# A decoder layer with reciprocals turned by VectorE and DMA, inputs loaded by channel, and Wo as high and low parts

### Which function is being tuned?

```python
x = layernorm(x + proj(softmax(mask(rope(q) @ rope(k).T / 4)) @ v))      # 16 heads of 16
q, k, v = x @ Wq + bq, ctx @ Wk + bk, ctx @ Wv + bv                      # 16 heads of 64
logits = q @ k.T / 8 + causal + slopes[h] * (i - j)
x = layernorm(x + (softmax(logits) @ v).concat() @ Wo + bo)
s = maximum(max(abs(x), -1), 1e-6) / 127
x = layernorm(x + (clip(round(x / s), -128, 127) @ Wf.T) * s * wf_scale + bf)
```

### What was edited?

The softmax reciprocals are no longer spread by GpSimd and turned by TensorE. VectorE transposes them in blocks of 32, the sync queue stores them in DRAM (four transfers a group) and loads them back, each row broadcast over the partitions of its head (eight transfers for the self-attention group, two for each of the four cross-attention groups). The division is at a fixed step (`DIVIDED`). The inputs x and the context are also given transposed; GpSimd splits them into high and low parts, where TensorE had turned them and ScalarE and VectorE had split them. The divided cross-attention values are split by GpSimd too, and Wo is split in the setup, so the Wo product is three products of parts in place of one in float32. The query weights are scaled by head in the setup, so that one position table serves all heads. The sync queue's order in a body is shown in the diff.

```diff
-    (0, "q0", -1), (1, "q1", -1), (3, "m3", -2), (4, "k2", -1), (8, "o2", -2), (9, "xT", 1), (11, "q2", -1),
-    (12, "qq", 1), (13, "q3", -1), (14, "kk", 1), (15, "k3", -1), (16, "v2", -1), (17, "xqT", -2), (19, "n1", 0),
-    (19, "vv", 1), (20, "v3", -1), (21, "ffn", -2), (21, "ctxT", 0), (23, "o1", 0), (24, "m0", -1), (24, "k0", 0),
-    (25, "k1", 0), (27, "m1", -1), (27, "v0", 0), (28, "v1", 0), (29, "x1T", 0), (30, "m2", -1),
+    (0, "q0", -1), (1, "q1", -1), (4, "k2", -1), (9, "o2", -2), (11, "q2", -1), (12, "qq", 1),
+    (13, "q3", -1), (14, "kk", 1), (15, "k3", -1), (16, "v2", -1), (18, "xqT", -2), (19, "vv", 1), (20, "v3", -1),
+    (21, "ffn", -2), (23, "o1", 0), (24, "k0", 0), (25, "k1", 0), (27, "v0", 0), (28, "v1", 0),
+    (29, "x1T", 0),
 ]
-GROUP_TURNED = {"n1": 8, "m0": 16, "m1": 20, "m2": 24, "m3": -4}
+SPLIT_STEPS = {28: 16, 30: 20, 2: -8, 5: -4}
+DIVIDED = {21: 8, 25: 16, 29: 20, 1: -8, 5: -4}
...
-        y2T = sb("y2T", [P, H // 2, T])
-
-        w1 = alibi[:, 0:6].rearrange("p (k n) t -> p k (n t)", k=KC)
-        w1r = alibi[:, 6:10].rearrange("p (k n) t -> p k (n t)", k=KC)
-        rope = alibi[:, 10:12]
-        rope_t = y2T[:, 0:4].rearrange("p (k n) t -> p k (n t)", k=KC)
-        rel, mask2 = y2T[:, 4], y2T[:, 5]
+        y2T_hl = [sb(f"y2T_{n}", [P, H // 2, T], f32r) for n in "hl"]
...
+            def store_recip(i, first):
+
+                if not head_of(i, first):
+                    return
+                o, k, heads = out_parity(first), kind_of(first), group_heads(first)
+                sp.wait_ge(recip_turned, out_use(i, first)[0] + 1)
+                rows = recip_dram[o].rearrange("h (q b r) -> b (h q) r", q=QT, r=32)
+                for m in range(4):
+                    sp.dma_start(rows[m, 0:2 * heads], recip_t[32 * m:32 * m + 2 * heads, o]).then_inc(recip_stored[k], 16)
+
+            def spread_recip(i, first):
+
+                if not head_of(i, first):
+                    return
+                o, k, heads = out_parity(first), kind_of(first), group_heads(first)
+                sp.wait_ge(recip_stored[k], 64 * groups_done(i, first))
+                wait(sp, y2_split, 2 * splits_done(i, first))
+                rows = recip_dram[o].rearrange("(a e) t -> a (e t)", e=2)
+                parts_of = P // (heads // 2)
+                for m in range(heads // 2):
+                    sp.dma_start(recip[m * parts_of:(m + 1) * parts_of, o], rows[m].partition_broadcast(parts_of)
+                                 ).then_inc(recip_loaded[k and 1 + o], 16)
+
+            def store_parts(i, n):
+
+                b = i + 1
+                wait_alone(sp, parts_ready, PARTS * b + 3 * n + 3)
+                if there(i):
+                    wait_alone(sp, stacks_loaded, 16 * SLOTS * 2 * b)
+                sp.dma_start(parts_dram[n].rearrange("l c p t -> p (l c) t"),
+                             parts[:, n].rearrange("p l c t -> p (l c) t")).then_inc(parts_stored[n], 16)
+
+            def load_stack(i, n):
+
+                b = i + 1
+                st, order = ((q_st, Q_PARTS), (k_st, K_PARTS))[n]
+                wait_alone(sp, parts_stored[n], 16 * b + 16)
+
+                if there(i):
+                    sp.wait_ge(scores_ready, head_of(i, H - 1)[3] + 1)
+                for s in range(SLOTS):
+                    sp.dma_start(
+                        st[s * D1:(s + 1) * D1],
+                        parts_dram[n, order[s]].rearrange("c (h d) t -> d (c h) t", d=D1),
+                    ).then_inc(stacks_loaded, 16)
+
             def body(i):
+                store_recip(i, -4)
...
+                spread_recip(i, -4)
+                store_recip(i, 8)
+                spread_recip(i, 8)
                 if there(i + 1):
-
-                    b = i + 1
-                    for n in range(2):
-                        wait_alone(sp, parts_ready, PARTS * b + 3 * n + 3)
-                        if there(i):
-                            wait_alone(sp, stacks_loaded, 16 * SLOTS * 2 * b)
-                        sp.dma_start(parts_dram[n].rearrange("l c p t -> p (l c) t"),
-                                     parts[:, n].rearrange("p l c t -> p (l c) t")).then_inc(parts_stored[n], 16)
-                    for n, (st, order) in enumerate(((q_st, Q_PARTS), (k_st, K_PARTS))):
-                        wait_alone(sp, parts_stored[n], 16 * b + 16)
-
-                        if there(i):
-                            sp.wait_ge(scores_ready, head_of(i, H - 1)[3] + 1)
-                        for s in range(SLOTS):
-                            sp.dma_start(
-                                st[s * D1:(s + 1) * D1],
-                                parts_dram[n, order[s]].rearrange("c (h d) t -> d (c h) t", d=D1),
-                            ).then_inc(stacks_loaded, 16)
+                    store_parts(i, 0)
+                    store_parts(i, 1)
+                store_recip(i, 16)
+                spread_recip(i, 16)
+                if there(i + 1):
+                    load_stack(i, 0)
+                store_recip(i, 20)
+                spread_recip(i, 20)
+                if there(i + 1):
+                    load_stack(i, 1)
                 if there(i - 2):
                     sp.wait_ge(ln_steps[2], LN_VECTOR * (i - 2) + LN_VECTOR)
                     sp.dma_start(tiles(out[i - 2]), y_out[:]).then_inc(out_stored, 16)
+                store_recip(i, 24)
+                spread_recip(i, 24)
...
-            def spread(i, first):
-
-                heads = 16 if first % STEPS < H else 4
-                use, _, _ = out_use(i, first)
-                o = out_parity(first)
-                wait_alone(pool, recip_h_ready, use + 1)
-                if not isinstance(use, int) or use > 1:
-                    wait_alone(pool, out_taken, use if heads == 16 else use - 1)
-                nc.gpsimd.tensor_copy(
-                    recip[:, o].rearrange("p (a d) -> p a d", a=2 * heads),
-                    recip_h[:, o, 0:2 * heads].unsqueeze(2).to_broadcast([P, 2 * heads, H * H // heads]),
-                ).then_inc(recip_ready, 1)
+            def split(halves, raw, loaded, steps, b):
+
+                wait_alone(pool, loaded, 16 * b + 16)
+                nc.gpsimd.tensor_copy(halves[0][:], raw[:]).then_inc(steps, 1)
+                wait_alone(pool, steps, 2 * b + 1)
+                nc.gpsimd.tensor_tensor(halves[1][:], raw[:], halves[0][:].bitcast(f32), ALU.subtract
+                                        ).then_inc(steps, 1)
+
+            split(xT_hl, xT_raw, xT_loaded, xT_split, 0)
+
+            def split_values(i, first):
+
+                if not head_of(i, first):
+                    return
+                o, use, n = out_parity(first), out_use(i, first)[0], 2 * (groups_done(i, first) - 1)
+                p = (first % STEPS - H) // 2
+                pool.wait_ge(out_taken, use + 1)
+                if p == 0 and there(i - 2):
+                    wait_done(pool, i, "o2")
+                y = recip[:, o].rearrange("p (k t) -> p k t", k=2)
+                nc.gpsimd.tensor_copy(y2T_hl[0][:, p:p + 2], y).then_inc(y2_split, 1)
+                pool.wait_ge(y2_split, n + 1)
+                nc.gpsimd.tensor_tensor(y2T_hl[1][:, p:p + 2], y, y2T_hl[0][:, p:p + 2].bitcast(f32), ALU.subtract
+                                        ).then_inc(y2_split, 1)
...
+                    if there(i) and t == 22:
+
+                        if there(i - 1):
+                            wait_done(pool, i, "v3")
+                            wait_done(pool, i, "k3")
+                        split(cT_hl, cT_raw, cT_loaded, cT_split, i)
+                    if there(i + 2) and t == 24:
+
+                        wait_done(pool, i, "vv")
+                        split(xT_hl, xT_raw, xT_loaded, xT_split, i + 2)
...
-                elif what in GROUP_TURNED:
-                    act.wait_ge(full, before + 1)
-                    nc.scalar.copy(recip[:, out_parity(GROUP_TURNED[what])], pb[:]).then_inc(taken, 1)
...
+                    of_head = wq_raw[:, :, h * D2:(h + 1) * D2]
+                    nc.vector.tensor_scalar(of_head, of_head, float(q_scales[h]), None, ALU.mult).then_inc(setup_dve, 1)
+                nc.vector.tensor_tensor(bq_c[:], bq_c[:], q_scale[:], ALU.mult).then_inc(setup_dve, 1)
...
-                        in1=(mask1 if kind == 1 else alibi[:, h])[:, T - (hi - lo):T],
-                        scale=-0.25 if kind == 1 else -0.125, scalar=BIG, op0=ALU.add, op1=ALU.min,
+                        in1=(mask1 if kind == 1 else rel_mask)[:, T - (hi - lo):T],
+                        scale=-0.25 if kind == 1 else -slopes[h], scalar=BIG, op0=ALU.add, op1=ALU.min,
...
+                    dve.wait_ge(recip_h_ready, use + 1)
+                    nc.vector.transpose(recip_t[:, o], recip_h[:, o]).then_inc(recip_turned, 1)
+
+            def divide_values(i, first):
+
+                o, k = out_parity(first), kind_of(first)
+                size = 16 if k == 0 else 4
```

(157 more changed lines are left out.)

76 lines of the change are left out of this document (32 added, 44 removed).

### What did one profiled run look like?

How to read it: one execution, slowest core, us unless ns; L and a number is a source line. 1 busy time by engine, 2 the same in 40 slices (tenths; PEclk the granted TensorE clock), 3 DMA queues, 4 the chain that set the end, 5 groups by cost and what they waited for, 6 DMA issues and landing times.

```text
span 1128.8 us, 27198 instructions
## 1 busy us (share of the span) xinstructions
PE 1056.8 (94%) x8920; PEld 876.2 (78%) x8920; DVE 825.3 (73%) x3306; ACT 760.3 (67%) x2712; POOL 227.9 (20%) x294
## 2 busy tenths in 40 slices
PE   3479999999999999999999999999999999999983
PEld 2367788887878888887888888787888888787762
DVE  4545678778777878777777877877787787778483
ACT  3457767776766768676776777677677767667360
POOL 2030203131120313121130313113031311301111
PEclk9799999999999999999999999999999999999997
DMA  8761706225070703407060430607052250700000
GB/s 256 89 78 27 104 2 74 41 44 71 2 113 2 85 29 54 61 15 100 2 85 29 65 50 28 86 2 103 11 75 40 41 73 1 104 2 1 11 10 10
DMA packets 95482, 58.65 MB, mean 52 GB/s; under 512 B 5872, under 2 KB 94192, under 8 KB 95344
## 3 DMA queue, kind: packets, MB, share of 16 engines
q1 hardware_dynamic: 94912, 56.92, 33.5%
q10 hardware_dynamic: 432, 0.01, 0.0%
HBM read 40.13 MB, written 16.78 MB: 50 GB/s over the span
## 4 chain that ended last, share of the span: by engine, by line
PE 88%; DVE 6%; ACT 2%; DMA 1%; issue 1%; SPq 1%; POOL 0%; DVEq 0%; POOLq 0%; ACTq 0%
PE proj_bank L868 20%; PE probsT_bank L1002 15%; PE out_bank L1034 12%; PE proj_bank L876 10%; PE proj_bank L966 10%; PE score_bank L991 9%; PE proj_bank L922 4%; PE proj_bank L883 3%; PE score_bank L984 3%; DVE probsT L771 2%; DVE masked L733 1%; PE proj_bank L860 1%; DMA k_st<-parts_dram 1%; ACT probs L583 1%; SPq L400 0%
## 5 line engine op out<-in xcount | busy, mean ns | idle before, releaser
L583 ACT ACTIVATE probs<-masked,neg_max 128x128 f32<-128x128 f32 (+1 forms) x1024 | 457.3, 452 | 249.1 <-DVE neg_max L733 247.3
L771 DVE COPY probsT<-probsT_bank 128x384 f32<-128x384 f32 x512 | 259.7, 549 | 42.9 <-PE probsT_bank L1002 42.8
L733 DVE CUSTOM_DVE_ANT_0 masked<-score_bank,alibi 128x128 f32<-128x128 f32 (+1 forms) x512 | 154.9, 354 | 105.9 <-PE score_bank L991 97.4
L1002 PE MATMUL probsT_bank<-ident,probs 128*128 128x128 f32 x1536 | 218.7, 278 | 4.7 <-ACT probs L583 3.5
L733 DVE CUSTOM_DVE_ANT_0 masked<-score_bank,mask 128x128 f32<-128x128 f32 (+1 forms) x512 | 152.5, 355 | 73.2 <-PE score_bank L984 71.6
L1002 PEld LDWEIGHTS probsT_bank<-ident,probs 128*128 128x128 f32 x1536 | 174.0, 141 | 33.0 <-issue 16.2
L583 ACT ACTIVATION_READ_ACCUMULATOR probs<-masked,neg_max 128x1 f32 x1024 | 198.4, 194 | 0.0
L1034 PE MATMUL out_bank<-probsT,v 128*32 128x256 f32 (+3 forms) x2048 | 146.9, 334 | 9.0 <-DVE probsT L771 8.8
L1034 PEld LDWEIGHTS out_bank<-probsT,v 128*32 128x32 f32 (+1 forms) x2048 | 92.6, 124 | 66.8 <-DVE probsT L771 19.5
L436 POOL COPY recip<-recip_h 128x512 f32<-128x512 f32 x80 | 48.9, 611 | 403.3 <-DVE recip_h L752 394.9
L966 PE MATMUL proj_bank<-wo_s,y2T 128*128 128x256 f32 x512 | 120.2, 379 | 0.7 <-ACT recip L531 0.7
(11 more groups left out here) (111 smaller groups left out, 1944.8 us busy)
## 6 DMA issues: line engine op xcount, KB each, us to landing
parts_dram<-parts SPq DMA_DIRECT2D x32, 384.0 KB, 3.3
q_st<-parts_dram SPq DMA_DIRECT2D x96, 128.0 KB, 5.6
k_st<-parts_dram SPq DMA_DIRECT2D x96, 128.0 KB, 9.7
x_in<-in_x SPq DMA_DIRECT2D x16, 256.0 KB, 3.1
c_in<-in_ctx SPq DMA_DIRECT2D x16, 256.0 KB, 3.1
out<-y_out SPq DMA_DIRECT2D x16, 256.0 KB, 2.2
k<-in_wk SPq DMA_DIRECT2D x1, 1024.0 KB, 8.8
v<-in_wv SPq DMA_DIRECT2D x1, 1024.0 KB, 10.9
```

The costliest lines, as they stand in the source:

```text
L583: done = nc.scalar.activation(probs[:, t % HEAD_SLOTS, lo:hi], masked[:, t % 2, lo:hi], ACT.Exp, bias=neg_max[:, t % 2, q:q + 1], scale=-1 ...
L733: done = nc.vector.tensor_tensor_reduce(out=masked[:, t % 2, lo:hi], in0=score_bank[t % 2][:, lo:hi], in1=(mask1 if kind == 1 else alibi[: ...
L771: nc.vector.tensor_copy(probsT[:, copy_slot(t)], probsT_bank[t % 2][:, 0:SC]).then_inc(turned_copied, 1)
L1002: done = nc.tensor.transpose(probsT_bank[t % 2][:, c * P:(c + 1) * P], probs[:, t % HEAD_SLOTS, c * P:(c + 1) * P], ident[:])
```

### How long did it take before?

| What | Value |
| --- | --- |
| Time, median of 3 runs | 1130.96 us (1128.65 to 1131.32) |
| The profiled execution's own time | 1130.64 us |
| Its span in the profile | 1128.8 us |
| TensorE busy | 1056.8 us (94%) |
| VectorE busy | 825.3 us (73%) |
| ScalarE busy | 760.3 us (67%) |
| GpSimd busy | 227.9 us (20%) |
| Chain that ended last, share of TensorE | 88% |
| Transfer of x, 256 KB, issue to landing | 3.1 us |
| Store of the result, 256 KB, issue to landing | 2.2 us |

### Faster or slower?

Change in run time: +1.6%.

The changed kernel takes 1149.52 us (median of 4 runs, 1144.65 to 1153.01) beside 1131.14 us before: a ratio of 1.0164, with a 95% interval of 1.0115 to 1.0213. It is slower by about 18 us. The profiled execution took 1153.01 us, the longest of the four, with a span of 1150.9 us.

A forecast was written before the change was run, and what follows sets the result against it. TensorE was taken to set the pace (busy 63.63 of 64.00 us); saving some 70 us would give about 1,060 us, waits take back 45 us, so 1,108 us was predicted, between 1,066 and 1,152 us 8 times in 10.

The forecast's parts named there:

- TensorE's saving: On TensorE, per batch: 3.1 us less of transposes, 1.3 us less of Wo product; 4.4 us together, some 70 us over 16.
- The trips through DRAM make the key stack late: In the sync queue: key loads 12 to 17 us later, a wait of some 3 us in 15 bodies, 45 us in all.
- The other engines: ScalarE and VectorE lose copies; GpSimd gains splits but has 13.82 us of work in 64; no time given back.
- The forecast's strongest way to the other side: Key stack and the division behind it late by 6 us a body, 90 us in all, ending near 1,150 us.

### Why the time rose where a fall was forecast

**The main cause.** One of the five reciprocal groups in a body, turned at step 24, makes its trip through DRAM between the loads of the query stack and of the key stack. The store lands late beside the loads of the query stack (4.13 us in one body read), the key loads are issued behind it, and TensorE stands still at the first scores of the next body. With that single wait taken away the kernel took 1114.48 us where the changed kernel takes 1149.52; with all five waits taken away 1106.14 us. With the whole reciprocal part undone, and the rest of the change left in, it took 1098.53 us, and 1131 us before the change. So the rest of the change gains 32 us, and the reciprocals by DMA cost 51 us, of which 35 us hang on the wait for that one trip. The other 16 us do not lie in the steady loop, where over eleven bodies one takes 63.05 us with that trip freed and 63.01 us with the reciprocals on TensorE. They lie in what comes ahead of and behind these eleven bodies, with the start and the end of the kernel, and no run took them apart.

**TensorE's saving: right.** The forecast was 4.4 us a body less work: 3.1 us of transposes and 1.3 us of the Wo product. TensorE's busy time at the full clock fell from 64.56 us a body to 60.23 us (with the one trip freed), which is 4.3 us.

**The trips through DRAM make the key stack late: right in place and about right in size.** The forecast was some 3 us a body at the key stack or at the division behind it. It had the key loads 12 to 17 us later; the last of them was issued 21.6 us ahead of the first scores before and is issued 6.8 us ahead of them now, 14.8 us later. TensorE waits 2.2 us a body for the key stack, and freeing the one trip shortens the body by 3.05 us, from 66.10 to 63.05. The forecast put the delay down to the order of the sync queue. That is only a part of it: with the stack loads moved to ScalarE's queue the store still took 4.87 us and the broadcast load 5.98 us, the division came late in place of the key stack, and the time was 1156.63 us. The trips and the stack loads slow one another, and what comes last is late. With the stack loads left out after the first batch, the sync queue's longest wait for a store fell from 5.7 to 1.9 us, TensorE waited for no transfer, and the time was 1110.85 us.

The Trainium skill, page "DMA: Bandwidth & Descriptors", section "Anatomy of one DMA — SWDGE (gpsimd) path", gives a fixed cost of about 2 us for a transfer that GpSimd issues, most of it until the write is confirmed. The reciprocals' transfers are issued by the sync engine, for which the page's figure does not speak; here the trace shows 2.1 us at the median for those whose landing it records, and 4.13 and 4.87 us for a store beside the stack loads.

**The step that failed: the sum took the late stack for the only thing that gives back.** It set 45 us against 70 us and so came out on the fast side. The other engines it put at nothing, because ScalarE and VectorE lose copies and GpSimd had only 13.82 us of work in 64: it read how busy they are, and not when their results reach TensorE. Measured in a body of the changed kernel, against a saving of 4.3 us:

| What gives back, us a body | Forecast | Measured |
| --- | --- | --- |
| TensorE waits for the key stack or the division | 3 | 2.2 |
| TensorE at the lower clock after that wait (61.11 less 60.23 us busy) | none | 0.9 |
| TensorE waits for VectorE's copies, beyond the 0.3 us of before | none | 1.1 |
| TensorE waits for GpSimd's split of the values | none | 1.2 |

Together these are 5.4 us; less 4.3 us that leaves about 1.1 us a body, and 1.17 us was measured (66.10 less 64.93). The three rows that the forecast left out are 3.2 us a body, twice its margin of 25 us over 15 bodies. The first of them hangs on the wait itself: in the same body, after 3 us of idling, TensorE ran for 4 us at a granted clock of 0.57, so that twelve products took 2.56 us in place of 1.40. The other two stay when the trip is freed (30.3 us in eleven bodies), and they are why even then the body is no shorter than with the reciprocals on TensorE: 63.05 us against 63.01, although TensorE has 2.0 us less to do.

The wait for GpSimd is new with the change: the split stands between the division and the Wo product. With Wo back in float32, and so no split, that wait was gone (1139.47 us in all). With the reciprocals back on TensorE, the split kept, and the divisions and splits up to two steps earlier, it did not occur in the eleven bodies either; whether the earlier splits or the work back on TensorE did that was not separated.

The forecast's strongest way to the other side ended near 1,150 us, and 1149.52 us was measured, but by another way: it had the key stack and the division late by 6 us a body, where 2.2 us were measured. That the two times meet is chance.

The wait for VectorE stands, in the bodies read, right behind one instruction, at a place where TensorE did not wait before. The rounding of the feed-forward input (`xq`), moved from step 15 to step 16, took 427 ns in the kernel before and takes 1374 ns after, in these rows (duration ns min/median/max) of the kernel before and then of the kernel after:

```profile
L724 DVE TENSOR_SCALAR xq<-y_out x11: 427/427/428, 242.8 to 892.5; 128x512 bf16<-128x512 f32 x11
```

```profile
L847 DVE TENSOR_SCALAR xq<-y_out x11: 1373/1374/1378, 252.4 to 912.7; 128x512 bf16<-128x512 f32 x11
```

It now stands beside an addition on GpSimd, and the copies that TensorE waits for come right behind it (start us, us, what, of the kernel after):

```profile
582.06 1.54 POOL L580 TENSOR_TENSOR x<-x,bf_b 128x512 f32<-128x512 f32 x1
582.50 1.38 DVE L847 TENSOR_SCALAR xq<-y_out 128x512 bf16<-128x512 f32 x1
583.80 1.01 DVE L895 COPY probsT<-probsT_bank 128x384 f32<-128x384 f32 x2
```

The rounding takes 0.95 us longer, and the wait for VectorE grew by 1.1 us a body. With the reciprocals back on TensorE the rounding took 714 ns and the wait was 0.7 us a body. In both kernels the rounding ends about 0.3 us after a GpSimd instruction that was running when it began (583.88 after 583.60 us here, 302.18 after 301.90 us there), as if held until then. That the two engines disturb one another there is argued from these times; no run took the GpSimd work away from that place alone.

### What carries over to other kernels?

A trip through DRAM has two landings in a row, and its length hung here on what else was being transferred at that moment; before moving a small step there, look for bulk loads in the same stretch and for what is issued behind the trip's wait. Another queue need not help against bulk loads: here the time was 1156.63 us with the stack loads on ScalarE's queue and 1149.52 us without that move. When work is taken from the engine that bounds the loop, ask when the other engines' results will reach it, and not only how busy they are: here its wait for VectorE went from 0.3 to 1.4 us a body and a wait of 1.2 us for GpSimd came up, and the gain is what is left after these waits.

### What did the runs show of the hardware?

A wait of about 3 us on TensorE cost more than itself: the granted clock in the 4 us behind it was 0.57, in a loop that runs at 1.00 with that wait gone. The reciprocals' transfers landed in 2.1 us at the median, of those whose landing is recorded. The sync queue's longest wait for one of their stores was 5.7 us beside the stack loads and 1.9 us without them, and with the stack loads on the other queue a broadcast load took up to 8.3 us to land. A VectorE rounding of 128x512 took 427, 714 or 1374 ns at the median in three kernels that differ in what stood beside it; the cause was not isolated.
